# Attention on one Trainium2 core: the order of maxima products and score products in a row of sixteen

**Profiler page.** The page is one execution under the profiler, slowest core; times in us unless marked ns, Lnnn a source line. Parts: engine busy times, 40 slices in busy tenths (PEclk is TensorE's granted clock), DMA queues, the critical chain, the costliest instruction groups (busy, mean ns, idle before and its releaser), DMA issues.

```text
span 1871.2 us, 26565 instructions
## 1 busy us (share of the span) xinstructions
PE 1844.3 (99%) x9290; PEld 1231.8 (66%) x9290; DVE 1474.2 (79%) x2529; ACT 1071.8 (57%) x1895; POOL 1088.3 (58%) x415
## 2 busy tenths in 40 slices
PE   8999999999999999999999999999999999999998
PEld 6888886555555555555555545777888888888886
DVE  6456667888888888888888888787797887888987
ACT  4223224666666666666666775666565655655655
POOL 1000004889998999889998898673343333333333
PEclk9999999999999999999999999999999999999999
DMA  7658547643224554352234223992011010210110
GB/s 275 232 217 235 225 150 182 139 85 80 65 64 95 114 114 114 85 113 64 63 63 91 103 86 114 331 326 85 23 45 63 28 45 23 68 45 23 46 46 24
DMA packets 120901, 205.31 MB, mean 110 GB/s; under 512 B 11255, under 2 KB 44023, under 8 KB 120183
## 3 DMA queue, kind: packets, MB, share of 16 engines
q1 hardware_dynamic: 120780, 203.82, 37.8%
HBM read 127.68 MB, written 80.74 MB: 111 GB/s over the span
## 4 chain that ended last, share of the span: by engine, by line
PE 91%; DVE 3%; DMA 2%; POOL 2%; issue 1%; SPq 1%; ACT 0%; DVEq 0%; POOLq 0%; ACTq 0%
PE att_sm L229 15%; PE att_st L914 13%; PE prj_pj L598 13%; PE att_o L928 12%; PE att_st L1814 10%; PE att_sm L1814 10%; PE att_den L948 4%; PE att_sm L1834 3%; PE att_o L1834 3%; PE att_st L1834 3%; PE att_den L1834 3%; DMA mrg_xt<-in_x 1%; POOL mrg_rstd L1367 1%; PE prj_tp L612 1%; PE att_sm L1503 1%
## 5 line engine op out<-in xcount | busy, mean ns | idle before, releaser
L236 DVE TENSOR_REDUCE att_mx<-att_sm 128x1 f32<-128x512 f32 x1024 | 626.5, 682 | 142.4 <-PE att_sm L229 142.4
L838 ACT ACTIVATE att_probs<-att_st 128x512 f32<-128x512 f32 x1024 | 522.0, 604 | 256.9 <-PE att_st L914 253.6
L802 POOL TENSOR_TENSOR att_psum<-att_probs 128x2048 f32<-128x2048 f32 x95 | 435.4, 4583 | 112.7 <-ACT att_probs L838 112.7
L1661 POOL TENSOR_TENSOR ffn_a<-ffn_a,ffn_v 128x512 f32<-128x512 f32 x128 | 219.1, 1712 | 370.9 <-DVE ffn_v L1674 370.9
L229 PE MATMUL att_sm<-att_ks,att_qs 96*128 96x512 f32 x1024 | 430.6, 422 | 1.1 <-DVE att_mx L236 1.0
L914 PE MATMUL att_st<-att_qs,att_ks 98*128 98x512 f32 x1024 | 390.3, 403 | 2.3 <-ACT att_probs L838 1.8
L229 PEld LDWEIGHTS att_sm<-att_ks,att_qs 96*128 96x128 f32 x1024 | 192.5, 188 | 183.4 <-issue 88.0
L798 POOL TENSOR_TENSOR att_psum<-att_psum,att_probs 128x2048 f32<-128x2048 f32 x64 | 294.3, 4599 | 9.5 <-POOL att_psum L798 0.5
L928 PE MATMUL att_o<-att_probs,att_vg 128*32 128x512 f32 x2048 | 245.7, 597 | 0.0
L914 PEld LDWEIGHTS att_st<-att_qs,att_ks 98*128 98x128 f32 x1024 | 190.7, 189 | 73.4 <-ACT att_probs L838 32.0
L1610 ACT ACTIVATE ffn_g<-ffn_v,mrg_lower_bias 128x512 f32<-128x512 f32 x128 | 92.8, 725 | 226.1 <-DVE ffn_v L1674 223.1
(11 more groups left out here) (164 smaller groups left out, 3035.5 us busy)
## 6 DMA issues: line engine op xcount, KB each, us to landing
att_qs<-q_hi SPq DMA_DIRECT2D x64, 256.0 KB, 10.0
att_ks<-k_hi SPq DMA_DIRECT2D x32, 512.0 KB, 10.5
prj_xt<-in_x SPq DMA_DIRECT2D x8, 1024.0 KB, 11.6
k_hi<-prj_kh SPq DMA_DIRECT2D x8, 1024.0 KB, 5.0
k_lo<-prj_kl SPq DMA_DIRECT2D x8, 1024.0 KB, 7.6
v<-prj_vt SPq DMA_DIRECT2D x8, 1024.0 KB, 4.4
att_qs<-q_lo SPq DMA_DIRECT2D x32, 256.0 KB, 8.6
att_ks<-k_lo SPq DMA_DIRECT2D x16, 512.0 KB, 14.6
```

Source lines behind the costliest of these rows:

```text
L236: nc.vector.tensor_reduce(self.mx2[h % 2][:, i // SB, i % SB:i % SB + 1], self.sm_ps[i % RING][:], AX_X, ALU.max).then_inc(self.sm_read, 1)
L802: nc.gpsimd.tensor_tensor(total[:], probs[:, e % PS], probs[:, e % PS + 1], ALU.add).then_inc(sum_done, 1)
L838: nc.scalar.activation(probs[:, s % PS, j], st_ps[(GH * s + j) % SCORES % RING][:], ACT.Exp, scale=SCALE).then_inc(exp_done, 1)
L1661: nc.gpsimd.tensor_tensor(a[:, b], a[:, b], v[:, b], ALU.subtract).then_inc(f_done, 1)
```

**Timings so far.**

- median of 3 runs: 1877.63 us (1873.62 to 1882.34)
- the profiled execution: 1873.08 us, span 1871.2 us
- granted TensorE clock, mean: 0.997
- PE matmul busy: 1844.3 us, 99%
- VectorE busy: 1474.2 us, 79%
- GpSimd busy: 1088.3 us, 58%
- ScalarE busy: 1071.8 us, 57%
- maxima products `att_sm` L229: 1024, each 128x512
- score products `att_st` L914: 1024, each 128x512
- reductions `att_mx` L236: 1024, 682 ns each
- exponentials `att_probs` L838: 1024, 604 ns each

**Computes.**

```python
def reference(x, ctx, g_xattn, g_ffn, ...):
    def _xattn(q, k, v):
        qh, kh, vh = proj(q, w_q, b_q), proj(k, w_k, b_k), proj(v, w_v, b_v)   # (4, 16, 1024, 32)
        scores = jnp.einsum('bhsd,bhtd->bhst', qh, kh) / np.sqrt(D_K)
        attn = jax.nn.softmax(scores, axis=-1)
        out = jnp.einsum('bhst,bhtd->bhsd', attn, vh)
        return out.transpose(0, 2, 1, 3).reshape(B, S, 512) @ w_o.T + b_o
    x = x + jnp.tanh(g_xattn[0]) * _xattn(_layernorm(x), ctx, ctx)
    x = x + jnp.tanh(g_ffn[0]) * _ffn(_layernorm(x))      # 512 -> 2048 -> 512, piecewise linear GELU on a grid
    return x
```

**Patch.** In each row the sixth `T` and the sixth `S` change places: the pair of adjacent `S` moves from places 12 and 13 to places 11 and 12 of the sixteen. The number of products, their operands, the waits of each, and the order within a kind stay.

```diff
 FIRST_ORDER = "TSTSTSST"
-ORDER = "TSTSTSTSTSTSSTST"
+ORDER = "TSTSTSTSTSSTSTST"
```

**Forecast.** PE was taken as the bound, by what a row loses at its ring waits. 0.00 us from 96 rows and 0.23 us from each of 32 crossing rows make 7.4 us more: 1885.0 us, between 1877 and 1891.

**Outcome.** Change in run time: +0.41%.

| | before | after |
|---|---|---|
| median of five runs | 1877.63 us (1873.62 to 1882.34) | 1884.44 us (1884.08 to 1887.54) |
| ratio, 95% interval | | 1.0041 (1.0028 to 1.0053) |
| the profiled execution | 1873.08 us, span 1871.2 us | 1884.08 us, span 1882.3 us |

The change costs 6.8 us, 0.4%. The stretch of the earlier trace rows looks the same after: PE is busy all the time, at the full granted clock, so neither the share nor the clock tells of the loss (columns: stretch, length, busy us of PE, PEld, VectorE, ScalarE and GpSimd with instructions, granted clock, DMA share, GB/s).

A forecast was written before the change was run, and what follows sets the result against it.

The forecast's parts named there:

- What bounds the kernel: Whole kernel: PE, busy 199.90 of 200 us, bounds it by what a row of sixteen products loses at ring waits.
- The crossing row: Every fourth row, crossing into a new half: maxima product 0.34 us later, the score behind it 0.23 us later, nothing absorbed.
- The rows inside a half: Three rows in four: the sixteenth product waits for VectorE in either order, so 0.00 us, at best 0.02, from 96 rows.
- The other side: Rows inside a half: sixteenth product not bound by VectorE, each of 96 rows regains 0.10 us, 9.6 us, giving 1875.4 us.
- The sum: Whole kernel: 32 crossing rows x 0.23 = 7.4 us more, 0.4%.

**Why the prediction was right, and where it was off.**

The main cause: a score whose bank isn't free now stands directly behind another score that also waited, with no maxima product between them to fill the time. This costs 0.23 to 0.24 us in each of the 30 rows that cross from one half into the next and hold maxima products; there the two scores wait for the exponentials two before them, and elsewhere for those three before. The new order in these rows alone took 1885.3 us, the new order in all rows 1884.4, the kernel before 1877.6.

- **What bounds the kernel.** The prediction said PE, by what a row of sixteen products loses at its ring waits. This held: the row distances on PE account for the difference, 6.7 us in the attention rows, without one that a lower clock had slowed, beside 6.8 us of the medians.
- **The crossing row.** At a half's start the banks' numbering begins anew, so the fifth and sixth scores of the row that crosses into it wait for the exponentials two before them and not three. The prediction had the sixth score's load start at the same time as before, the maxima product 0.34 us behind it, and the next score 0.23 us later than before. Measured: the load starts 2.89 us into the row in both traces, the maxima product 0.34 us behind it (889.57 to 889.91), the next score at 890.15, the last product 0.24 us later in the row than before (4.17 against 3.93, so nothing behind absorbed it), and the row takes 7.20 us where it took 6.97. With the scores' banks numbered through the whole run, so that every score waits for the one three before, the row takes 6.82 us in either order and the new order costs nothing: 1872.5 us against 1874.3.
- **The rows inside a half.** The prediction gave them 0.00 us, at best 0.02, since the sixteenth product waits for VectorE in either order. The distances stayed at 5.96 and 6.82 us, the sixteenth product's load stayed 3.68 us behind the row's start, and the new order in these rows alone changed neither distance. VectorE's part was shown by halving its reductions, with half of the columns left out of the maxima: the rows became 5.91 and 6.75 us, in both orders (one run of each). But the prediction told only half of it. ScalarE is just 0.05 to 0.07 us behind VectorE in these rows, so that each of the two would hold the row's end at nearly the same place.
- **The other side.** The rival, in which the sixteenth product isn't bound by VectorE, had each of these rows regain the 0.10 us of an unhidden load, 9.6 us in all. It falls twice: the change regained nothing, and with the maxima products' waits for VectorE reduced from 237 to 2, a row gained no more than 0.07 us.
- **The sum.** 32 x 0.23 = 7.4 us counted two rows too many: the first half has no row that crosses into it, and the row that crosses into the last half holds no maxima products, so the order does nothing there. 30 x 0.235 is 7.05 us, and the medians show 6.8, with an interval of 5.3 to 10.0. For the same reason the rows inside a half are 92 and not 96. Both are small, and the likeliest time, 1885.0, lay 0.6 us from the measured one; that closeness is in part luck, as the interval is wider than the miscount.

What a late load costs: in the crossing row after the change, the sixth score's load starts at 889.57 us, after its wait, and the matmul behind that score at 889.91, 0.34 us later. Where the loads are hidden, one matmul follows the other by 0.235 us (four of them from 889.91 to 890.85), so 0.105 us is lost. The Trainium skill, "TensorE: Matmul & The Clock Gate", section "LDWEIGHTS (loading the stationary operand)", gives the load as its columns over 1.2 in ns; for 128 columns this makes an estimate of 107 ns. The trace agrees as to what is lost, but the load's own row shows 188 to 189 ns. The same page, "Step-by-step: what each phase is for", has the load pulled ahead of the running matmul into a background buffer; the trace agrees: the load at 888.56 had waited 0.17 us for VectorE, and the matmuls ahead of it and behind it start at 888.44 and 888.68, 0.24 us apart.

**What to carry to other kernels.**

When products of two kinds share an engine and each waits on a ring of its own, a product of the other kind between two that wait is what hides the wait, so read for each place which release is due last there, and do so for each kind of row: here three rows of four were indifferent, and the fourth made the result. Where a ring's length doesn't divide the length of a block, look at the block's seam: the numbering there shortens the distance, and numbering through is what gives a gain (1874.3 us in the old order and 1872.5 in the new, against 1877.6). Count the rows that hold both kinds: where one kind runs ahead, it has run out before the last seam. Compare the distance from row to row, not the sum of waits: with the new order in the rows inside a half alone, the loads' waits for VectorE and ScalarE rose from 97.5 to 107.5 us with no row longer.

**What the runs showed beside.**

The rows repeat within 0.01 to 0.02 us over 800 us, while the time of a kernel moves by some us from execution to execution, and part of this lies ahead of them: the first of the compared attention rows began between 314.99 and 319.35 us in the traces of the kernels with full reductions. So the trace's row distances could tell 0.05 us a row apart, where the medians could hardly. What moves the start wasn't looked into.

A drop to the lower clock lengthened one of the last rows by 1.6 to 1.7 us in several traces (the granted clock was 0.83 to 0.87 in the 10 us that hold most of the drop, and 1.00 in the kernel before). One row took 7.91 us, against 6.29, after the change and with the new order inside the halves only, and 7.98 with the old order and the banks numbered through; another took 7.05, against 5.43, with the new order in the crossing rows only, and two were slowed with the new order and the halved reductions. In the kernel before, in the one with the new order and the banks numbered through and in the one with the old order and the halved reductions it was absent. So it comes with either order. It may be a second reason for which medians of kernels alike in their rows lie a microsecond or two apart; that, and what brings the drop about, wasn't looked into.
